# Part of the node product placed between the tables and the edge loop of a GNN stack, five weight loads placed inside the loop, and the node rows added during the aggregate's copies

**Profile.** One profiled execution on the slowest core, in us unless ns is written; L12 is line 12 of the kernel. 1 busy time (PEld: TensorE's weight loads), 2 busy tenths in 40 slices (PEclk: granted clock), 3 DMA queues, 4 the chain that ended last, 5 costly groups with the idle time before them and its releaser, 6 DMA issues.

```text
span 822.4 us, 13270 instructions
## 1 busy us (share of the span) xinstructions
PE 756.0 (92%) x3669; PEld 567.2 (69%) x3670; DVE 609.7 (74%) x1117; ACT 425.2 (52%) x841; POOL 282.8 (34%) x290
## 2 busy tenths in 40 slices
PE   6889898899899947999999999999999998779996
PEld 5666776563356426888888888888888643737774
DVE  7898878996647307999999999899998336344577
ACT  3444112431533117888888878888888325432340
POOL 2312101001410067766665666666620005421120
PEclk9899999999999968999999999999999999569998
DMA  9532305004001967755566565556532000000001
GB/s 242 185 107 86 110 1 204 1 1 141 27 0 45 352 151 163 150 126 113 126 124 119 114 127 117 119 115 132 114 73 77 1 1 20 1 0 1 0 0 51
DMA packets 41674, 74.73 MB, mean 91 GB/s; under 512 B 12723, under 2 KB 17227, under 8 KB 41262
## 3 DMA queue, kind: packets, MB, share of 16 engines
q0 software_dynamic: 18352, 46.24, 25.4%
q1 hardware_dynamic: 23294, 28.13, 10.7%
HBM read 66.75 MB, written 7.60 MB: 90 GB/s over the span
## 4 chain that ended last, share of the span: by engine, by line
PE 76%; DVE 14%; ACT 4%; issue 3%; DMA 1%; POOL 1%; DVEq 0%; ACTq 0%; SPq 0%; POOLq 0%
PE banks L705 10%; PE banks L981 7%; PE banks L970 7%; PE banks L969 7%; PE banks L968 7%; PE banks L734 4%; PE banks L711 4%; PE banks L713 4%; PE banks L712 4%; PE banks L997 4%; PE banks L946 3%; PE banks L963 2%; PE banks L952 2%; PE banks L951 2%; DVE smx L1255 2%
## 5 line engine op out<-in xcount | busy, mean ns | idle before, releaser
L401 POOL DMA_INDIRECT WA<-dst_table,idx_now x68 | 113.7, 1672 | 25.2 <-issue 20.4
L970 PE MATMUL banks<-w_hi,h_lo 128*128 128x512 f32 x272 | 107.6, 395 | 0.0
L969 PE MATMUL banks<-w_lo,h_hi 128*128 128x512 f32 x272 | 107.5, 395 | 0.0
L968 PE MATMUL banks<-w_hi,h_hi 128*128 128x512 f32 x272 | 107.4, 395 | 0.0
L392 POOL DMA_INDIRECT WA<-src_table,idx_now x68 | 73.2, 1077 | 36.9 <-POOL idx_now L388 26.4
L981 PEld LDWEIGHTS banks<-oh,mB 128*128 128x128 f32 x600 | 77.3, 191 | 7.7 <-issue 1.9
L981 PE MATMUL banks<-oh,mB 128*128 x600 | 74.3, 269 | 0.9 <-issue 0.9
L1383 DVE SCALAR_TENSOR_TENSOR mB<-uB,banks 128x512 f32<-128x512 f32 x68 | 46.7, 687 | 23.4 <-ACT uB L612 22.5
L610 ACT ACTIVATE uB<-uB 128x512 f32<-128x512 f32 x68 | 43.1, 634 | 34.8 <-DVE uB L1405 34.2
L607 ACT ACTIVATE eA<-banks 128x512 f32<-128x512 f32 x68 | 40.6, 597 | 38.4 <-PE banks L952 37.9
L969 PEld LDWEIGHTS banks<-w_lo,h_hi 128*128 128x128 f32 x272 | 51.1, 188 | 12.2
(11 more groups left out here) (258 smaller groups left out, 1811.9 us busy)
## 6 DMA issues: line engine op xcount, KB each, us to landing
WA<-in_L_gnn_W SPq DMA_DIRECT2D x6, 1024.0 KB, 6.9
eaT<-eaT_dram SPq DMA_DIRECT2D x34, 128.0 KB, 2.2
WA<-in_L_gnn_W POOLq DMA_DIRECT2D x4, 1024.0 KB, 10.2
eaT_dram<-eaT_out SPq DMA_DIRECT2D x3, 1280.0 KB, 4.5
WA<-in_L_gnn_Ws SPq DMA_DIRECT2D x3, 1024.0 KB, 14.7
WA<-in_edge_attr SPq DMA_DIRECT2D x2, 768.0 KB, 10.7
WA<-src_table,idx_now POOLq DMA_INDIRECT x68
WA<-dst_table,idx_now POOLq DMA_INDIRECT x68
```

Source lines behind the costliest of these rows:

```text
L401: eng.indirect_dma_start(out=G[:, 2 * k + j, :], out_offset=None, in_=dst_table, in_offset=bass.IndirectOffsetOnAxis(ap=idx_now[:, k, 2 + ...
L968: eng.matmul(to, hi, w2_hi[:, c, :], start=False, stop=False)
L969: eng.matmul(to, hi, w2_lo[:, c, :], start=False, stop=False)
L970: mm = eng.matmul(to, lo, w2_hi[:, c, :], start=False, stop=(c == NT - 1))
```

**Timings so far.**

| what | value |
|---|---|
| median of 3 runs | 826.65 us (826.14 to 827.51) |
| profiled execution: its time, its span | 824.23 us, 822.4 us |
| busy share of the span: PE, DVE, ACT, POOL | 92%, 74%, 52%, 34% |
| chain that ended last, by engine: PE, DVE, ACT, issue, DMA | 76%, 14%, 4%, 3%, 1% |
| one 1024 KB load of `L3_gnn_Ws`, issue to landing, median | 14.7 us |
| one 128 KB load of edge attributes, issue to landing, median | 2.2 us |

**Task.**

```python
def mish(x):
    return x * jnp.tanh(jax.nn.softplus(x))
src, dst = (edge_index[0], edge_index[1])
edge_feat = jnp.concatenate([x[src], x[dst], edge_attr], axis=-1)
h = mish(edge_feat @ W1 + b1)
messages = mish(h @ W2 + b2)
agg = jax.ops.segment_sum(messages, dst, num_segments=x.shape[0])
u = mish(jnp.concatenate([x, agg], axis=-1) @ W3 + b3)     # the third product
out = u @ W4 + b4
y = x + out
return layer_norm(y) * gamma + beta
...
h = jnp.maximum(_layernorm(x, axis=-1), 0.0)
x = x + _L1_gnn_ref(h, edge_index, edge_attr_64, L1_gnn_W1, ..., L1_gnn_beta)
```

**Modification.** The first half of `W3` is loaded before the loop as it was. Its second half, `W4` and the three `Ws` are loaded inside the loop. The node shares of quarters 1 and 2 and half of quarter 3 follow the tables at once; the rest of quarter 3 comes ahead of step 2. DVE adds the bias and keeps these three shares in spare rows of `brow`. The node share of quarter 0 stays in the drain, ahead of step T+3. The gathers of groups 0 to 3 have another order, and the first edge attributes are loaded earlier. Behind the loop the matmuls with `ident` follow the aggregate's copies one by one, ahead of the aggregate shares; DVE then adds the kept shares.

```diff
+        SPARE = (G2, BE2, B1, B4)
...
             eng.wait_ge(s["ff2_ready"], NT)
-            for c in range(2):
-                eng.dma_start(slot(3 + c), rows(ins["L1_gnn_W3"][c * D:(c + 1) * D, :])).then_inc(s["w3_in"], 16)
+            eng.dma_start(slot(3), rows(ins["L1_gnn_W3"][0:D, :])).then_inc(s["w3_in"], 16)
...
-            eng.wait_ge(s["w2lo_done"], NT)
-            eng.dma_start(slot(2), rows(ins["L1_gnn_W4"])).then_inc(s["w4_in"], 16)
-            eng.wait_ge(s["ff2_ready"], NT)
-            for l in range(LAYERS):
-                eng.dma_start(slot(5 + l), rows(ins["L3_gnn_Ws"][l, 0:D, :])).then_inc(s["wx_in"], 16)
...
-            with eng.Fori(0, QUADS - 1) as i:
+            def load_groups(i):
                 eng.wait_ge(s["preA"], 4 * i + 2)
                 load_group(2 * i + 2, 0, s["eaT0"])
                 eng.wait_ge(s["preA"], 4 * i + 4)
                 load_group(2 * i + 3, 1, s["eaT1"])
+            load_groups(0)
+            eng.wait_ge(s["w3_in"], 16)
+            eng.dma_start(slot(4), rows(ins["L1_gnn_W3"][D:2 * D, :])).then_inc(s["w3_in"], 16)
+            load_groups(1)
+            eng.wait_ge(s["w2lo_done"], NT)
+            eng.dma_start(slot(2), rows(ins["L1_gnn_W4"])).then_inc(s["w4_in"], 16)
+            for l in range(LAYERS):
+                load_groups(2 + l)
+                eng.dma_start(slot(5 + l), rows(ins["L3_gnn_Ws"][l, 0:D, :])).then_inc(s["wx_in"], 16)
+            with eng.Fori(2 + LAYERS, QUADS - 1) as i:
+                load_groups(i)
...
-            for g in range(6):
-                if g == 2:
-                    eng.wait_ge(s["tab_ready"], 2 * NT)
-                if g >= 4:
-                    eng.wait_ge(s["preA"], 2 * (g - 4) + 2)
+            gather_src(0, 0)
+            gather_src(1, 1)
+            eng.wait_ge(s["tab_ready"], 2 * NT)
+            gather_src(2, 2)
+            eng.wait_ge(s["dst_stored"], 16 * NT)
+            gather_dst(0, 0)
+            gather_dst(1, 0)
+            gather_src(3, 3)
+            gather_dst(2, 0)
+            for g in (4, 5):
+                eng.wait_ge(s["preA"], 2 * (g - 4) + 2)
                 gather_src(g, g % 4)
-                if g == 1:
-                    eng.wait_ge(s["dst_stored"], 16 * NT)
-                if g:
-                    gather_dst((g - 1) % 4, (g - 1) // 4)
+                gather_dst((g - 1) % 4, (g - 1) // 4)
...
+            def node_share(f, k, operand, chunks=range(NT), first=0):
+                for c in chunks:
+                    mm = eng.matmul(bank[f], slot(k)[:, c, f * P:(f + 1) * P], operand[:, c, :],
+                                    start=(c == first), stop=(c == NT - 1), skip_group_check=True)
+                return mm
+            front, back = range(NT // 2), range(NT // 2, NT)
+            eng.wait_ge(s["w3_in"], 16)
+            for f in (1, 2):
+                eng.wait_ge(s["qtab_taken"], f + 1)
+                node_share(f, 3, hT).then_inc(s["tab_ready"], 1)
+            eng.wait_ge(s["qtab_taken"], NT)
+            node_share(3, 3, hT, front)
+
             eng.wait_ge(s["ptab_taken"], NT)
-            eng.wait_ge(s["qtab_taken"], NT)
+            eng.wait_ge(s["u_x"], 1)
...
             for n in range(8):
+                if n == 2:
+                    node_share(3, 3, hT, back).then_inc(s["tab_ready"], 1)
+                if n == 3:
+                    eng.wait_ge(s["u_x"], NT - 1)
                 step(n, n % 4, n // 4, n // 2, 0, scatters=n >= 6, second=n >= 3)
...
-                if n in (T + 1, T + 3):
-                    eng.wait_ge(s["w3_in"], 32)
-                    eng.wait_ge(s["mishA"], min(n - 2, T))
-                    node_share(n // 2 - T // 2, 3, hT)
+                if n == T + 3:
+                    eng.wait_ge(s["mishA"], T - 1)
+                    node_share(0, 3, hT)
                 step(n, n % 4, n // 4, n % 8 // 2, n // 8, first=n < T, second=n < T + 3)
             for t in range(NT):
                 mm = close(bank[4 + t][:, :])
             mm.then_inc(s["agg_ready"], 1)

+            eng.wait_ge(s["hb_done"], 3 * NT)
+            for t in range(NT):
+                eng.wait_ge(s["agg_taken"], t + 1)
+                eng.matmul(bank[4 + t][:, :], ident[:, :], h[:, t, :], start=True, stop=False)
+            eng.wait_ge(s["w3_in"], 32)
+            eng.wait_ge(s["mishA"], T)
             eng.wait_ge(s["mishB"], T)
-            node_share(2, 3, hT)
-            node_share(3, 3, hT)
-            eng.wait_ge(s["agg_taken"], NT)
             for f in range(NT):
-                node_share(f, 4, mask)
-            eng.wait_ge(s["w4_in"], 16)
-
-            eng.wait_ge(s["hb_done"], 3 * NT)
-            for t in range(NT):
-                eng.matmul(bank[4 + t][:, :], ident[:, :], h[:, t, :], start=True, stop=False)
+                node_share(f, 4, mask, first=0 if f else NT).then_inc(s["u_ready"], 1)
+            eng.wait_ge(s["w4_in"], 32)
...
+            def take_share(f):
+                eng.wait_ge(s["tab_ready"], 2 * NT + f)
+                eng.tensor_scalar(brow[:, SPARE[f], :], bank[f][:, :], bcol[:, 16 + f:17 + f], None, ALU.add
+                                  ).then_inc(s["u_x"], 1)
+            take_share(1)
+            take_share(2)
...
                 step(n, n % 4, split=n >= 1, second=n >= 3, finish=n >= 4)
+                if n == 1:
+                    take_share(3)
...
-                eng.tensor_scalar(kT[:, f, :], bank[f][:, :], bcol[:, 16 + f:17 + f], None, ALU.add).then_inc(s["u_x"], 1)
+                if f:
+                    eng.tensor_tensor(kT[:, f, :], bank[f][:, :], brow[:, SPARE[f], :], ALU.add).then_inc(s["u_x"], 1)
+                else:
+                    eng.tensor_scalar(kT[:, f, :], bank[f][:, :], bcol[:, 16 + f:17 + f], None, ALU.add).then_inc(s["u_x"], 1)
```

More of the change, by code:

```diff
@@ L274, in _, with load_group @@
             eng.wait_ge(s["ff2_ready"], NT)
-            for c in range(2):
-                eng.dma_start(slot(3 + c), rows(ins["L1_gnn_W3"][c * D:(c + 1) * D, :])).then_inc(s["w3_in"], 16)
+            eng.dma_start(slot(3), rows(ins["L1_gnn_W3"][0:D, :])).then_inc(s["w3_in"], 16)
             eng.wait_ge(s["hb_done"], 2 * NT)
-            eng.dma_start(brow[:, L2B2, :], spread("L2_gnn_b2")).then_inc(s["rows1_in"], 16)
-            eng.wait_ge(s["w2lo_done"], NT)
-            eng.dma_start(slot(2), rows(ins["L1_gnn_W4"])).then_inc(s["w4_in"], 16)
-            eng.wait_ge(s["ff2_ready"], NT)
-            for l in range(LAYERS):
-                eng.dma_start(slot(5 + l), rows(ins["L3_gnn_Ws"][l, 0:D, :])).then_inc(s["wx_in"], 16)
+            eng.dma_start(brow[:, L2B2, :], spread("L2_gnn_b2")).then_inc(s["w4_in"], 16)
+            def load_group(g, k, loaded):
+                eng.dma_start(eaT[:, k, :].bitcast(f32), eaT_dram[:, bass.ds(g * (2 * P), 2 * P)]).then_inc(loaded, 16)
+            eng.wait_ge(s["ea_out"], 16 * len(EAT_PARTS))
+            load_group(0, 0, s["eaT0"])
+            load_group(1, 1, s["eaT1"])
             for t in range(NT):
@@ L291, in _ @@
                 eng.dma_start(dst_table[t * P:(t + 1) * P, :], v[:, t, :]).then_inc(s["dst_stored"], 16)
-            def load_group(g, k, loaded):
-                eng.dma_start(eaT[:, k, :].bitcast(f32), eaT_dram[:, bass.ds(g * (2 * P), 2 * P)]).then_inc(loaded, 16)
-            eng.wait_ge(s["src_stored"], 16 * NT)
-            eng.wait_ge(s["dst_stored"], 16 * NT)
-            eng.wait_ge(s["ea_out"], 16 * len(EAT_PARTS))
-            load_group(0, 0, s["eaT0"])
-            load_group(1, 1, s["eaT1"])
-            with eng.Fori(0, QUADS - 1) as i:
+            def load_groups(i):
                 eng.wait_ge(s["preA"], 4 * i + 2)
@@ L993, in _ @@
                 clear(bank[4 + t][:, :])
[L994 to L1000, removed]
             def step(n, q, quad, g, g_use, first=True, scatters=True, second=True):
@@ L1024, in _ @@
             mm.then_inc(s["agg_ready"], 1)
-            eng.wait_ge(s["mishB"], T)
-            node_share(2, 3, hT)
-            node_share(3, 3, hT)
-            eng.wait_ge(s["agg_taken"], NT)
-            for f in range(NT):
-                node_share(f, 4, mask)
-            eng.wait_ge(s["w4_in"], 16)
             eng.wait_ge(s["hb_done"], 3 * NT)
             for t in range(NT):
+                eng.wait_ge(s["agg_taken"], t + 1)
                 eng.matmul(bank[4 + t][:, :], ident[:, :], h[:, t, :], start=True, stop=False)
+            eng.wait_ge(s["w3_in"], 32)
+            eng.wait_ge(s["mishA"], T)
+            eng.wait_ge(s["mishB"], T)
+            for f in range(NT):
+                node_share(f, 4, mask, first=0 if f else NT).then_inc(s["u_ready"], 1)
+            eng.wait_ge(s["w4_in"], 32)
             order = [(t, c) for t in (0, 1) for c in range(NT - 1)] + [(t, NT - 1) for t in (0, 1)]
@@ L1359, in _ @@
             end_block(LN_B, LN_IN1, 1, G2, sum_ff, y, s["x1_ready"])
-            eng.wait_ge(s["rows1_in"], 16 * 5)
+            eng.wait_ge(s["rows1_in"], 16 * 4)
```

(5 more changed lines are left out.)

**Effect.** New time over old: 0.9924, so faster.

| | kernel before | changed kernel |
|---|---|---|
| median, first comparison | 826.39 us (824.27 to 827.51, 4 runs) | 818.31 us (817.34 to 819.40, 4 runs) |
| ratio, with its 95% interval | | 0.9924 [0.9905, 0.9943] |
| median, second comparison | 825.05 us (12 runs) | 819.54 us (6 runs) |
| ratio, with its 95% interval | | 0.9929 [0.9910, 0.9947] |
| profiled execution: time, span | 824.23 us, 822.4 us | 818.50 us, 817.0 us |

The ratio sets runs against runs made beside them. By it the change is worth 0.71 to 0.76%, some 6 us; the two medians of the first comparison lie 8.1 us apart. The two profiled spans lie 5.4 us apart.

What follows compares the result with a forecast made beforehand. TensorE was taken to bound the drain and what follows, the gathers the loop's opening. Gains of 1.8 + 2.7 + 3.5 = 8.0 us gave 818.6 us, range 814.5 to 822.5.

Steps and rivals of the forecast that it cites:

- That the shares cost nothing at the opening: Loop's opening: two and a half quarters' shares, 8.6 us, fit into TensorE's idle 9.97 and 3.98 us and cost nothing.
- That they keep the clock up: Loop's opening: the shares placed in TensorE's idle times before the first two groups keep its clock up.
- The opening's gain of 1.8 us: Loop's opening: second group's rows come some 4 us earlier, but first steps wait for the mish; 1.8 us gained.
- The drain's 2.7 us: Drain: a 3.44 us share goes away, 0.7 us of waiting for h_lo comes back; 2.7 us gained.
- The 3.5 us behind the drain: After the drain: 19.6 us instead of 22.5, fourth product's first tile some 3.8 us earlier; 3.5 taken for clock risk.
- one dip of the clock: After the drain: a clock dip costing 1.9 us, paid before the change and equally in the changed kernel.
- a second one only as a chance: Wait for the mish before the fourth product: if the clock falls there, 1.8 us are lost again.
- a gain of 3.8: Fourth product: its first tile comes some 3.8 us earlier than at 688.26.
- That the five loads do no harm in the loop: Loop: the five loads meet gathers and attribute loads, but the next attribute load is due only 10 us after its request.
- the rival of 833.6 us: Loop: each of five loads holds up gathers or attribute loads, TensorE stands 3 us each, 15 in all; slower, chance 0.05.

**Why the time fell, and where the forecast was right and wrong.**

The forecast was 818.6 us in a range of 814.5 to 822.5, from three gains: 1.8 us at the loop's opening, 2.7 in the drain, 3.5 behind it. The time is 818.31 us, a ratio of 0.9924 [0.9905, 0.9943] and, in a second comparison, 0.9929 [0.9910, 0.9947]. That is some 6 us, less than the 8.0 forecast; that the time itself was met to 0.3 us is in good part luck: the two medians happen to lie 8.1 us apart, and the errors of two terms have opposite signs. Of the three gains one was too small, one right, and one nearly missing.

**The main cause.** Three of the four node shares, 3.44 us of TensorE each and 10.3 in all, no longer stand in the loop's drain (the steps behind the last tile's start) and behind it, where TensorE sets the pace. With these shares moved, but the node rows left behind the shares, the stage from the last tile's second product to the first tile of the fourth product took 53.5 us instead of 58.4: 4.9 us gained. The rest of the 10.3 us went into waits that the shares had covered (0.7 us for the second product's operand, 2.25 for the aggregate's copies) and into the clock: the closing matmuls took 0.9 us more, and the aggregate shares stood 3.3 us above their full speed where the six shares before stood 1.9 above it. Adding the node rows during the aggregate's copies took 2.0 us of that back (55.5). With shares and node rows changed alone the ratio was 0.9948 [0.9930, 0.9966], with loads and gathers changed alone 0.9989 [0.9973, 1.0006]. By the traces the other half of the gain is the opening. It is 2.75 us shorter, and the shares have no part in it: with loads and gathers changed alone it took 334.5 us, with shares and node rows changed alone 337.3, and before 337.4. With the loads alone put back the opening took 1.0 us longer than in the changed kernel, with the order of the gathers alone put back 1.8 us longer.

**That the shares cost nothing at the opening** was right, for all three of them (two and a half behind the tables, the last half ahead of step 2). TensorE's idle time before the first group fell from 9.97 to 0.62 us. That they keep the clock up came true in the changed kernel (the first transposes took 0.66 us instead of 1.11), though with the old loads and gathers, behind 2.71 us of waiting, they took 1.12 even with the shares. It was worth nothing: the mish on DVE and ACT sets the first steps, and without the shares, at the low clock, the opening was as short.

**The opening's gain of 1.8 us** was too small; it was 2.75. The forecast saw the earlier rows of the second group and missed the stores of the tables. Behind 5 MB of weights on the same queue the first table's stores landed after 10.3 us, and after 2.0 with the loads moved; the second table's landed after 3.5 and 2.6. GpSimd could start on the second table's rows 3.0 us after its last copy instead of 4.5 (295.75 less 292.73, and 297.55 less 293.06).

**The drain's 2.7 us** was right to a tenth. From the last tile's step to the second product behind the share that was removed it took 8.69 us instead of 11.38, with 0.73 us of waiting in between.

**The 3.5 us behind the drain is the step that failed**: it was 0.4. From the start of the share that stays in the drain to the first statistics of the fourth product it took 40.05 us before and 39.65 after. The forecast had one dip of the clock (a stretch at 1.2 instead of 2.4 GHz granted), 1.9 us, and a second one only as a chance, priced at 1.8, against a gain of 3.8. Both came, and the first came earlier. The closing matmuls took 1.83 us instead of 0.96, the node rows 5.61 instead of 3.43, and behind an idle time of 2.49 us the first ten records of the fourth product took 6.27 us, where ten at the full clock take 4.3 (from 6.02 us for 14). Beyond the dip that was counted, these come to 0.9, 0.3 and 2.0 us, 3.2 of the 3.4 us that are missing from the 3.8. Why the first dip came earlier stays open. With the node rows put back behind the shares they filled that idle time, the second dip was gone, and the kernel took 816.49 us, ratio 0.9900 [0.9886, 0.9915].

**That the five loads do no harm in the loop** was right, against the rival of 833.6 us. From 340 to 400 us TensorE was busy for 59.74 of 60 us and from 400 to 460 for 60.00, the loads of `L3_gnn_Ws` landed in 6.6 us instead of 14.7, and with the loads put back ahead of the loop the kernel was no faster, 0.9961 [0.9947, 0.9975] against 0.9929 [0.9910, 0.9947].

What stays open: by time, loads and gathers alone gave 0.11% (from 0.27% faster to 0.06% slower), some 0.9 us, where the trace shows the loop ending 2.8 us earlier. In that execution the rest of the program behind the mish took 1.5 us longer than before, and no run isolates why. TensorE stood at half its clock for 37.8 us there instead of 35.5 (added up from the granted clock of 10 us stretches), but for as long in the changed kernel, whose rest took only 0.6 us longer than before. The profile of the kernel before has the shortest rest of the eight profiled executions.

**What to carry to other kernels.**

Work that depends on nothing late belongs into a stretch in which its engine waits for a transfer; what it is worth is read where it is taken away, not where it is put. Matmuls without a deadline can serve again where a later wait needs filling: here the node rows on the path made the stage 2.0 us longer than the same matmuls in the later wait, where they also kept the clock up. Large loads without haste are better issued behind small stores for which the next stage waits: here the other order made the opening 1.0 us longer.

**What the runs showed of the hardware.**

The granted clock fell to 1.2 GHz in the drain without a long idle time. In the changed kernel TensorE's longest pause before the fall was 0.85 us, with small scatter matmuls around it and 1.34 us busy in the 2 us from 648 to 650; the clock was back at 2.4 GHz by 658. The Trainium skill ("TensorE: Matmul & The Clock Gate", section "Why this matters for your kernels") speaks of idle gaps between bursts of matmuls; this trace shows a fall with none longer than 0.85 us.

The moment of the fall was not the same in every kernel, though the drain's matmuls up to it are. In the kernel with the loads put back, the one with the gathers put back and the changed one, the closing matmuls took 0.98, 1.47 and 1.83 us, the node rows behind them 5.37, 6.12 and 5.61, and the stage 54.35, 55.62 and 55.53.

The spread of the times also differs: 820.91 to 828.26 us over 20 runs of the kernel before, 821.1 to 826.5 over 12 runs with loads and gathers alone, and 818.80 to 820.19 over 6 runs of the changed kernel in the second comparison. With gathers put back it was 818.11 to 823.74 over 9. A range grows with the number of runs, and no run explains the rest.
